# AdaLN retention block on eight cores: k transposed by DMA for three of four row tiles, weight loads of the FFN issued block by block

### What is the reference?

```python
mod = (silu(c) @ wmod).reshape(8, 6, 1, -1)       # sa, ca, ga, sb, cb, gb; ga and gb clamped away from 0
h = layernorm(x) * (1 + ca) + sa
# retention, 8 heads of 128, per batch row of 2048 positions
q, k, v = h @ Wq, h @ Wk, h @ Wv
scores = (q @ k.T) / sqrt(128) * decay            # decay[n, m] = gamma_h ** (n - m) for n >= m, else 0
ret = scores @ v                                  # then normalised per head: (ret - mean) * rsqrt(var + 1e-6)
x = x + ga * ((silu(h @ W_G) * ret) @ W_O)
h = layernorm(x) * (1 + cb) + sb
hidden = h @ W1 + b1                              # 4096 wide
imag = w_imag * sin(theta + 0.1 * hidden)
act = relu(hidden + (cos(theta) * w_real + sin(theta) * w_imag) * imag * 0.1)
x = x + gb * (act @ W2 + b2)
```

### What does the change do?

For tiles two to four (heads n >= 8 of 32), TensorE no longer transposes k. SyncE's queue issues a DMA transpose of the k ring into `ktm`, and VectorE scales `ktm` in place; ScalarE's copy of the transposed k goes away. The loads of whole row tiles, four in a row before, are issued one after every second residual store. W1 and W2 are issued one block at a time, each behind a matmul group that has finished; rows of the `gb` modulation are loaded earlier. In tile one the norm statistics and the normalisation of the next tile are cut into pieces over several steps, ScalarE copies k first in a step, and `av` moves behind the k projection; `av` and `gate` of a tile's last heads move by one group. In the last stage the addition of the scaled bias moves ahead of the wait for the matmul.

```diff
-HT_STEP = [[], [], [], [], [], [0, 1], [2, 3, 4], [5, 6, 7]]
+HT_STEP = [[], [], [], [], [], [], [0, 1, 2], [3, 4, 5, 6, 7]]
...
+                def k_transposed(n):
+
+                    wait_copied(sync, ("k", n))
+                    sync.wait_ge(s_kv, n - 1)
+                    sync.dma_start_transpose(ktm[n % 2][:, :, :],
+                                             kring[n % 2][:, :, :].rearrange("p c d -> p (c d)")
+                                             ).then_inc(s_ktr[n % 2], 16)
...
                 transposed(4)
-                for i in range(4, 8):
-                    issue(("x2", i))
                 for g in range(8):
+                    k_transposed(24 + g)
                     if g >= 2:
                         gated_transposed(22 + g)
                     res_store(16 + g)
+                    if g % 2 == 0:
+                        issue(("x2", 4 + g // 2))
...
-                wait_full(gpsimd, ("vg", 3, 7))
+                for k in range(4, 8):
+                    summed("gb", k - 4)
+                    row_load("gb", k)
                 for dk in range(8):
+                    wait_full(gpsimd, ("vg", 3, 7 + dk))
                     w1_block(0, dk)
-                for k in range(4, 6):
-                    summed("gb", k - 2)
-                    row_load("gb", k)
-                wait_full(gpsimd, ("vg", 3, 15))
-                for dk in range(8):
-                    w1_block(1, dk)
-                hpre_free(4)
-                for k in range(6, 8):
-                    row_load("gb", k)
                 gpsimd.dma_start(gbb2[:, :], b2_h.to_broadcast([128, D])).then_inc(s_b2, 16)
                 for h in range(8):
                     wait_full(gpsimd, ("q", 24 + h))
+                    w1_block(1, h)
                     w1_block(2, h)
                     wait_full(gpsimd, ("k", 24 + h))
                     w1_block(3, h)
-                for f in range(4):
+                gpsimd.wait_ge(s_gated, 32)
+                for f in range(8):
+                    wait_full(gpsimd, ("w1", 0, f + 1))
+                    w2_block(0, f)
+                gpsimd.wait_ge(s_cons, ITEM[("x2", 7)] + 1)
+                for f in range(8):
+                    wait_full(gpsimd, ("w1", 0, f + 9))
                     w2_block(1, f)
-                gpsimd.wait_ge(s_cons, ITEM[("x2", 7)] + 1)
-                for f in range(4, 8):
-                    w2_block(1, f)
-                gpsimd.wait_ge(s_gated, 32)
-                w2_quarter(0)
                 wait_full(gpsimd, ("wo", 3, 7))
-                w2_quarter(2)
-                w2_quarter(3)
+                for q in (2, 3):
+                    for f in range(8):
+                        wait_full(gpsimd, ("w1", 0, 17 + (8 * (q - 2) + f) * 7 // 8))
+                        w2_block(q, f)
...
                     mm.then_inc(s_sc, 1)
+                    if n >= 8:
+                        return
                     if n > 0:
                         tensor.wait_ge(s_ktm, n)
...
                     if j == 0:
-                        av(n0 + 6)
                         skt(n0 + 7)
                     elif j == 1:
+                        av(n0 + 6)
                         kv(n0 + 7)
...
                         proj("q", wq, n)
-                        if s >= 2:
+                        if s >= 2 and t > 0:
                             av(n - 2)
                         if s >= 1:
                             skt(n - 1)
                         proj("k", wk, n)
+                        if s >= 2 and t == 0:
+                            av(n - 2)
...
                     wait_full(scalar, key)
+                    if n >= 10:
+                        scalar.wait_ge(s_ktr[n % 2], 16 * ((n - 8) // 2))
                     scalar.activation(kring[n % 2][:, :, :], bank(key)[:, :], AF.Copy
                                       ).then_inc(sem_copied(key), 1)
...
-                        if s >= 1:
+                        if s >= 1 and t == 0:
                             ktm_copy(n - 1)
+                        if t == 0:
+                            k_copy(n)
                         if s >= 2:
                             squares(n - 2)
                             if t < 3:
                                 m4_cast(n - 2)
-                        k_copy(n)
+                        if t > 0:
+                            k_copy(n)
...
+                def ktm_scale(n):
+                    h = n % 8
+                    vector.wait_ge(s_ktr[n % 2], 16 * ((n - 8) // 2 + 1))
+                    vector.tensor_scalar(ktm[n % 2][:, :, :], ktm[n % 2][:, :, :], cols[:, h:h + 1], None, ALU.mult
+                                         ).then_inc(s_ktm, 1)
...
                         if s >= 1:
                             mask(n - 1)
+                            if t > 0:
+                                ktm_scale(n - 1)
                             states(n - 1)
...
-                        if t == 0 and s == 1:
-                            ln_stats(from_stream(1))
-                        if t == 0 and s == 3:
-                            ln_normalise(1, in_slots(1), s_cons)
+                        if t == 0 and 1 <= s <= 3:
+                            ln_stats(from_stream(1), ([0], [1], [2, 3])[s - 1])
+                        if t == 0 and 4 <= s <= 5:
+                            ln_normalise(1, in_slots(1), s_cons, ([0, 1], [2, 3])[s - 4])
...
-                        wait_full(vector, key)
                         if e == 0:
                             vector.wait_ge(s_gbb2, 1)
+                        vector.wait_ge(s_xl[n % 3], 16 * (n // 3 + 1))
+                        after(vector.tensor_add(xr[:, :], xr[:, :], gbb2[:, cs]))
+                        wait_full(vector, key)
                         vector.tensor_mul(tb[:, :], bank(key)[:, :], gb[:, cs]).then_inc(sem_copied(key), 1)
                         wait_copied(vector, key)
-                        after(vector.tensor_add(tb[:, :], tb[:, :], gbb2[:, cs]))
-                        vector.wait_ge(s_xl[n % 3], 16 * (n // 3 + 1))
                         vector.tensor_add(xr[:, :], xr[:, :], tb[:, :]).then_inc(s_outr, 1)
```

More of the change, by code:

```diff
@@ L78, in row_slot_table @@
     for k in range(8):
-        place[("gb", k)] = (2, 3, 0, 1, 0, 1, 8, 9)[k]
+        place[("gb", k)] = (2, 3, 0, 1)[k % 4]
     table, count = {}, [0] * 12
@@ L323, in build_program @@
         s_tr = [sem(f"s_hpre{c}_transposed") for c in range(4)]
+        s_ktr = [sem(f"s_kring{i}_transposed") for i in range(2)]
         s_gtr = [sem(f"s_gated{i}_transposed") for i in range(3)]
@@ L431, in _ @@
                 transposed(2)
-                for c in range(4):
-                    issue(("x", 12 + c))
                 for g in range(8):
+                    k_transposed(8 + g)
                     if g >= 2:
@@ L437, in _ @@
                     res_store(g)
+                    if g % 2 == 0:
+                        issue(("x", 12 + g // 2))
                 for n in (14, 15):
@@ L441, in _ @@
                 transposed(3)
-                for i in range(4):
-                    issue(("x2", i))
                 for g in range(8):
+                    k_transposed(16 + g)
                     if g >= 2:
@@ L447, in _ @@
                     res_store(8 + g)
+                    if g % 2 == 0:
+                        issue(("x2", g // 2))
                 for n in (22, 23):
@@ L514, in w2_block @@
                     gpsimd.dma_start(w2[q][:, f, :], W2_h[fk * 128:(fk + 1) * 128, :]).then_inc(s_w2[q], 16)
-                def w2_quarter(q):
-                    for f in range(8):
-                        w2_block(q, f)
                 gpsimd.memset(ones[:, :], 1.0).then_inc(s_ones, 1)
@@ L969, in tail_before @@
                     if j == 0:
-                        ktm_copy(n0 + 7)
+                        if t == 0:
+                            ktm_copy(7)
+                        if t >= 1:
+                            ln2_std(t - 1)
+                    elif j == 1:
                         squares(n0 + 6)
@@ L973, in tail_before @@
                             m4_cast(n0 + 6)
-                        if t >= 1:
-                            ln2_std(t - 1)
                     elif j == 3:
@@ L1033, in _ @@
                                 m4_cast(n - 2)
-                        k_copy(n)
+                        if t > 0:
+                            k_copy(n)
+                        if t == 0 and s == 4:
+                            ln_std(1)
                         if s >= 1:
                             m_cast(n - 1)
-                        if t == 0 and s == 2:
-                            ln_std(1)
                         if t == 0:
@@ L1113, in quantum_amplitude, with ln_stats @@
                     vector.sem_inc(s_qdone, 1)
-                def ln_stats(srcs):
-                    for c in range(4):
+                def ln_stats(srcs, part=range(4)):
+                    for c in part:
```

(19 more changed lines are left out.)

### Where does the old version spend its time?

One profiled execution on the slowest core, in us unless ns is written; L12 is line 12 of the kernel. 1 busy time (PEld: TensorE's weight loads), 2 busy tenths in 40 slices (PEclk: granted clock), 3 DMA queues, 4 the chain that ended last, 5 costly groups with the idle time before them and its releaser, 6 DMA issues.

```text
span 881.1 us, 13191 instructions; the slowest of 8 cores (876.0 to 881.1 us)
## 1 busy us (share of the span) xinstructions
PE 791.4 (90%) x4028; PEld 371.5 (42%) x4028; DVE 517.7 (59%) x1030; ACT 311.9 (35%) x726; POOL 97.1 (11%) x153
## 2 busy tenths in 40 slices
PE   3489789899999997668979999999999999999997
PEld 1134444454455443324424444444444444444443
DVE  6585659878658744447757126784237842377422
ACT  3244474376546634337313301333003430044100
POOL 5135002300000141201203000000000000000000
PEclk9989899999999999779999999999999999999999
DMA  8999985786465699998499714113221132200021
GB/s 250 267 306 213 258 177 152 139 253 159 94 232 143 167 207 199 246 181 148 73 215 169 119 44 144 52 49 72 84 74 57 49 73 84 80 5 1 25 77 66
DMA packets 88469, 119.00 MB, mean 135 GB/s; under 512 B 48081, under 2 KB 48337, under 8 KB 88402
## 3 DMA queue, kind: packets, MB, share of 16 engines
q1 hardware_dynamic: 69248, 73.42, 31.5%
q0 software_dynamic: 18576, 44.57, 24.7%
q10 hardware_dynamic: 578, 0.18, 0.1%
HBM read 113.95 MB, written 16.78 MB: 148 GB/s over the span
## 4 chain that ended last, share of the span: by engine, by line
PE 61%; DMA 16%; DVE 9%; SPq 5%; issue 4%; ACT 3%; DVEq 0%; POOL 0%; ACTq 0%; POOLq 0%
PE pb L785 25%; PE pb L834 22%; PE pb L696 7%; DMA xres<-L_attn_X 6%; DMA x_scratch<-xres 4%; SPq L394 4%; DMA slot<-wmod_T 3%; PE pb L685 3%; DMA wvf<-L_attn_Wv 2%; PE pb L767 2%; DVE row L1178 1%; DMA wk<-Wk_by_head 1%; SPq L363 1%; DVE chain L1247 1%; ACT junk L938 1%
## 5 line engine op out<-in xcount | busy, mean ns | idle before, releaser
L834 PE MATMUL pb<-hT,w1q 128*128 128x512 bf16 x1024 | 225.3, 381 | 8.1 <-DVE xres L1276 6.3
L785 PE MATMUL pb<-w2q,act 128*128 128x512 bf16 x1024 | 221.7, 379 | 2.1 <-DVE t L1387 2.1
L1056 ACT ACTIVATE u<-pb,be_c 128x512 bf16<-128x512 f32 x128 | 87.8, 689 | 233.9 <-PE pb L834 228.7
L834 PEld LDWEIGHTS pb<-hT,w1q 128*128 128x128 bf16 x1024 | 100.0, 98 | 130.9 <-issue 13.2
L785 PEld LDWEIGHTS pb<-w2q,act 128*128 128x128 bf16 x1024 | 100.1, 98 | 123.1 <-issue 2.5
L1387 DVE SCALAR_TENSOR_TENSOR t<-u,ap_c,pb 128x512 f32<-128x512 bf16 x128 | 95.5, 746 | 36.1 <-ACT u L1056 35.1
L1412 DVE TENSOR_TENSOR t<-pb,gb 128x512 f32<-128x512 f32 x32 | 22.1, 692 | 148.9 <-PE pb L785 148.9
L767 PE MATMUL pb<-wo,gT 128*128 128x512 bf16 x256 | 64.3, 396 | 16.6 <-DVE xres L1276 15.2
L1391 DVE TENSOR_SCALAR act<-t,vecs_sb 128x512 bf16<-128x512 f32 x128 | 62.4, 487 | 14.4 <-DVE t L1387 0.9
L696 PE MATMUL pb<-hT,wq 128*128 128x512 bf16 x256 | 63.8, 394 | 5.7 <-DVE qring L1220 2.8
L696 PE MATMUL pb<-hT,wk 128*128 128x512 bf16 x256 | 62.3, 387 | 0.0
(11 more groups left out here) (133 smaller groups left out, 794.8 us busy)
## 6 DMA issues: line engine op xcount, KB each, us to landing
row<-wmod_T POOLq DMA_DIRECT2D x32, 512.0 KB, 7.7
slot<-wmod_T SPq DMA_DIRECT2D x16, 512.0 KB, 19.5
xres<-L_attn_X SPq DMA_DIRECT2D x32, 256.0 KB, 5.0
x_scratch<-xres SPq DMA_DIRECT2D x32, 256.0 KB, 5.3
slot<-x_scratch SPq DMA_DIRECT2D x16, 512.0 KB, 6.2
w1q<-L_ffn_W POOLq DMA_DIRECT2D x32, 256.0 KB, 13.3
w2q<-L_ffn_W POOLq DMA_DIRECT2D x32, 256.0 KB, 14.2
xres<-x_scratch SPq DMA_DIRECT2D x32, 256.0 KB, 3.1
```

Source lines behind the costliest of these rows:

```text
L785: mm = tensor.matmul(p[:, :], act[:, fk, c * 128:(c + 1) * 128], w2[fk // 8][:, fk % 8, half * 512:(half + 1) * 512], start=(first and fk ...
L834: mm = tensor.matmul(p[:, :], w1[q][:, dk, f * 128:(f + 1) * 128], hT0[:, dk, :], start=(dk == 0), stop=(dk == 7))
L1056: scalar.activation(u_b[n % 2][:, :], bank(key)[:, :], AF.Sin, bias=be_c[:, fk:fk + 1], scale=0.1).then_inc(s_sin, 1)
```

### How fast was the old version?

| what | value |
|---|---|
| time, median of 3 | 885.18 us (882.88 to 885.65) |
| the profiled execution's own time | 882.76 us |
| its span, slowest core | 881.1 us (cores 876.0 to 881.1) |
| TensorE matmul busy | 791.4 us, 90% |
| VectorE busy | 517.7 us, 59% |
| ScalarE busy | 311.9 us, 35% |
| chain that ended last | PE 61%, DMA 16%, DVE 9%, SyncE's queue 5% |
| DMA | 119.00 MB moved, mean 135 GB/s |
| granted TensorE clock, mean | 0.972 |

### Did it help?

Run time went up by 2.9%.

The changed kernel takes 912.7 us (median of 4; three of them lie between 909.1 and 915.1 us) against 885.4 us for the kernel before: 2.9% slower, ratio 1.029, 95% interval 1.0239 to 1.0341.

A forecast was written before the change was run, and what follows sets the result against it. The prediction took TensorE to bound the kernel nearly everywhere, except where the last retention tile and first FFN tile share the DMA engines with weight loads. Its sum: 885 - 11 - 3 - 2 + 3 = 872 us, range 852 to 892.

The forecast's parts named there:

- the price of this path: Tiles two to four: waits from k's DMA transposes and scaling, some 3 us in all, expected in tile four.
- a short VectorE operation: Between a k projection and its `kv`: fits into 6.2 us with a copy and a transpose of 4.2 us.
- nearly no wait: Tiles two and three: `kv` would hardly wait for the transposed and scaled k; no us were counted there.
- its own rival: Tile four: DMA saturated, k transposes take some 10 us, eight steps lose 32 us; about 900 us, slower 0.24.
- the expected gains: Whole kernel: 11 us of idle recovered, 3 us from transposes leaving TensorE, 2 us from shorter chains.
- The gain of the transposes: TensorE, 24 heads: k transposes of 0.22 us a head leave, 5 us, of which 3 us are counted.
- The gain of the pacing: Last retention tile and first FFN tile: spread loads recover 40% of 27 us of idle, about 11 us.
- Tile one and the end: Tile one and the kernel's end: shorter chains give 2 us.
- the k part: Tiles two to four: k's transposes leaving TensorE save 3 us, the new DMA path adds 3 us of waits.

### Why was the prediction wrong?

**The main cause.** The kernel went from 885.4 to 912.7 us because k of tiles two to four no longer comes from TensorE and ScalarE but through a DMA transpose and a scaling on VectorE, and `kv`, the matmul that takes k and v, waits for it: 63.3 us on the slowest core. With k alone put back on TensorE, the changed kernel took 876.3 us; with this part alone in the kernel before, 939.4 us. The step of the prediction that failed is the price of this path. It was put at 3 us of waits in all, because a copy, a transpose and a short scaling were found to fit into the 6.2 us between a k projection and its `kv`; it cost 912.7 - 876.3 = 36.4 us. Two mechanisms make it up.

**VectorE's loop.** The prediction priced the scaling as "a short VectorE operation" and VectorE's queue ahead of it at nothing. It is short (0.34 us), but it stands in VectorE's queue behind the residual, the statistics, the q copy and the mask of the step, and `kv`, which waits for it, releases VectorE's next states. In the kernel before, `kv` did not wait for VectorE's work of the same step, and a step took 6.3 us. Now the loop is closed, and a step cannot be shorter than all of VectorE's work plus one `kv`: with VectorE scaling and no DMA transpose of k the steps of tile three took 7.3 us on average and the tile 88.5 us, against 79.3 us with k on TensorE and 89.0 us in the changed kernel. With the DMA transpose kept and the scaling left out, on the same chip, it took 81.3 us. In tile three this mechanism is nearly the whole loss. The prediction expected "nearly no wait" in tiles two and three; the changed kernel waited 11.9 and 9.6 us there (medians over the cores).

**The landing.** The prediction took the median landing of the gated heads' transposes, 4.2 us over the whole kernel, and found that it just fits into 6.2 us. The trace of the kernel before already had another number for the stage that matters, from 325 to 460 us:

```profile
DMA to landing us min/median/max: 2.4/10.8/20.2
```

The k transposes had a median of 6.4 us, and in tile four 14.4 us on the slowest core (12.0 us over all cores). With the decay scaling left out, so that `kv` waited for the DMA alone, 31.1 us of waits stayed in tile four and 7.4 and 3.4 us in tiles two and three. With two of the four W1 quarters moved behind tile four, the landing there fell from 12.0 to 6.6 us (medians over the cores) and the tile from 119.4 to 97.9 us: the three W1 blocks of a step keep the DMA engines busy, and a chain that used to be free of DMA now goes through them. The prediction allowed 3 us for tile four; the changed kernel waits 33.5 us there. That was the mechanism of its own rival, that each transpose takes some 10 us and eight steps lose 32 us, about 900 us in all. The rival was the better forecast, but it put the whole loss into tile four and none into tiles two and three, which grew by 8.3 us each. Its 900 us also keeps all of the expected gains; with little of the idle time won back, as it says, its own terms add up to 885 + 32 - 3 - 2 = 912 us.

**How the two add.** Against the changed kernel with k on TensorE, the DMA without VectorE's scale costs 7.8, 2.0 and 10.6 us in tiles two, three and four, VectorE's scale without the DMA 6.4, 9.2 and 2.6 us, both together 9.6, 9.7 and 17.5 us. They overlap in tile two. In tile four the two together cost 4 us more than their sum, but the two kernels that hold one mechanism each ran on a chip where the kernel before takes 894.4 instead of 885.4 us, so the shares are good to a few us and this excess isn't shown. Nor are all of the waits in `kv` a loss: with VectorE scaling and no DMA transpose, `kv` waits 16.7 us in tile four for a tile that is 2.6 us longer, because VectorE stands there for the residual loads that TensorE waits for otherwise.

**The gain of the transposes.** The prediction counted 5 us of TensorE time removed and 3 us kept. The matmuls did go, but TensorE's busy time is 795.5 us with 3932 matmuls, and 795.2 us with k on TensorE and 4028 matmuls. More of the matmuls ran at the lower clock (granted clock in tile four 0.83, against 0.92 with k on TensorE), and nothing was gained.

**The gain of the pacing.** The prediction counted 11 us recovered in the stretch of tile four and the first FFN tile, by issuing the loads block by block and further apart. With k on TensorE and all of this pacing, tile four takes 101.9 us instead of 106.6, and the first W1 stage 90.3 instead of 87.2: 1.6 us together. TensorE's waits for residuals are 15.5 + 5.7 us there, against 15.2 + 6.3 us before the change. The pacing spreads the loads, but the stretch still has the same bytes to move, which may be why; no run tests it. That these waits read 0.2 us in the changed kernel is no gain: TensorE stands earlier, at `kv`, while the residuals land.

**What was right, and what was luck.** Tile one and the end were to give 2 us: with k on TensorE tile one ends 1.7 us earlier (124.5 against 126.2 us, 1.0 us of it already at the first v projection), and what stands behind the first W1 stage is 0.8 us shorter. Without its k part the sum of the prediction gives 885 - 11 - 2 = 872 us, where 876.3 us were measured, and the sign was lost in the k part alone. That the two are so close is partly luck: the pacing gave 1.6 us and not 11, tiles two and three became 1.3 and 1.4 us shorter, which the prediction did not count, and 876.3 us is one execution; against the profiled one of the kernel before, 882.8 us, it is 6.5 us shorter.

**What stays open.** In tiles two and three, too, k's transposes land later than the gated heads', which are as large (medians 5.8 and 5.3 against 2.5 and 2.8 us). The order on SyncE's queue goes with it: none landed before a transfer issued ahead of it, and in tile three those with no earlier transfer in flight took 2.8 us, the others 5.7 us. Half of them stand directly behind the load of a row tile, which the change itself had put there. No run moved them to the front of the queue, so what that would save is not shown.

### What carries over to other kernels?

An operation that is put between a producer and its consumer costs what stands ahead of it in its engine's queue, not its own duration: look whether the consumer's result releases the same engine, because then a loop closes and the whole work of that engine becomes the step time (7.3 us instead of 6.3 here, for an operation of 0.34 us). Before a hop goes from an engine to a DMA, take the landing time from the stage where it is to run, under that stage's loads (a median of 12.0 us here, not 4.2), and look at what stands ahead of it in the DMA queue. And a wait that vanishes from the profile is a gain only if no other wait has taken its place ahead of it.

### What did the runs show of the hardware?

A DMA transpose of 128x512 bf16 within SBUF landed in 2.4 us at the least, and in up to 24.5 us beside the weight loads. Of the 448 transposes of k and of gated heads in the changed kernel (8 cores), none landed before a transfer issued ahead of it on SyncE's queue. A wait costs more than its length: after 9.25 us at a standstill, eight matmuls took 3.62 us instead of 1.89, and the granted clock averaged 0.75 to 0.82 in tile four, a mix of the levels 1.2 and 2.4 GHz. The Trainium skill ("TensorE: Matmul & The Clock Gate", section "What's actually happening") knows these two levels; the doubled duration agrees.
